# A message-passing network of eight layers: nine message slots, three-tile loads and a third PSUM bank

### What does this kernel compute?

```python
# second graph layer (relations, 8 heads of 32), shortened
h_all = einsum('nf,rof->rno', x, W)                 # 8 relations
h_src = h_all[edge_type, src]
w = exp(scores - amax[dst])                         # 8 weights per edge
w = w / segment_sum(w, dst)[dst]
out = segment_sum(h_src * w[..., None], dst)
...
# last graph layer (2 heads of 128), shortened
e = concat([cos(rel_t * Wt + bt), msg]) @ We
key_j = k[src] + e
alpha = einsum('ehc,ehc->eh', q[dst], key_j) / sqrt(128)
alpha = exp(alpha - segment_max(alpha, dst)[dst])
alpha = alpha / segment_sum(alpha, dst)[dst]
out = segment_sum((v[src] + e) * alpha[..., None], dst) + (x @ Wskip + bskip)
```

### What does the change do?

Both sum loops get nine slots for one-hots and messages, in memory of their own or of buffers that are free by then. The second graph layer now builds one-hots, weights and messages for three tiles in one instruction each, from three-tile loads into eight buffers, with its VectorE and SyncE parts in straight-line code. The passes of TensorE's and ScalarE's loops grow from 6 to 18 tiles, the first 18 being straight-line; TensorE loads a window number for each of those and for every sixth tile of the others. In the last graph layer's first loop, edge vectors and queries rotate over three banks each instead of two.

```diff
+        LONG = 18
+        def long_tiles(eng, body, first, count, rest=0):
+            for b in range(LONG):
+                body(first, b)
+            with eng.Fori(first + 1, first + count // LONG) as i:
+                for b in range(LONG):
+                    body(i, b)
+            for b in range(rest):
+                body(first + count // LONG, b)
+        def long_tile(i, b, lag=0):
+            if isinstance(i, int) and not 0 <= i * LONG + b - lag < T:
+                return None
+            return i * LONG + (b - lag), (b - lag) % LONG
...
-        def onehots_of(dve, t, b):
-            return dve.tensor_tensor(oh[:, b:b + 3, :], iota[:, 0:P].unsqueeze(1).broadcast_to((128, 3, P)),
+        def onehots_of(dve, to, t, b):
+            return dve.tensor_tensor(to[:, b:b + 3, :], iota[:, 0:P].unsqueeze(1).broadcast_to((128, 3, P)),
                                      srt[:, ds(t, 3), DLOC - 1].unsqueeze(2).broadcast_to((128, 3, P)), ALU.is_equal)
...
                     windows[0] = pe.value_load(widi[0:1, ds(tile[1], 1)], min_val=0, max_val=512 * 8 ** U)
+                w = pe.scalar_reg_alu(ALU.logical_shift_right, windows[0], 3 * k) if k else windows[0]
+                return pe.snap(pe.scalar_reg_alu(ALU.bitwise_and, w, 7 * 512), min_val=0, max_val=(W - 1) * 512)
+        def long_window(pe, i, b, lag):
+            if tile := long_tile(i, b, lag):
+                k = 0 if isinstance(i, int) else b % U
+                if k == 0:
+                    windows[0] = pe.value_load(widi[0:1, ds(tile[0], 1)], min_val=0, max_val=512 * 8 ** U)
                 w = pe.scalar_reg_alu(ALU.logical_shift_right, windows[0], 3 * k) if k else windows[0]
...
         hbuf = G1.work(P, 2 * W * (C + NH), u=2, w=W)
+        hx_at = G1.at
         hx = G1.work(128, U * (C + NH), u=U)
         sums_at = G1.at
-        msg1 = G1.work(128, 3 * (C + 8), u=3)
+        G1.work(128, 3 * (C + 8))
+        SLOTS = 9
+        msg1 = G1.work(128, SLOTS * (C + 8), at=hbuf_at + T * NH, u=SLOTS)
+        oh1 = G1.work(128, SLOTS * P, at=hbuf_at + T * NH + SLOTS * (C + 8), u=SLOTS)
         acc1 = G1.work(P, W * (C + 8))
...
         wt_at, wn_at = places[2]["WT"][0], places[2]["Wn"][0]
+        ROWS_B = 8
+        back = G1.work(128, ROWS_B * 3 * C, at=wn_at, b=ROWS_B)
         sc1 = G1.work(128, T * 9, at=wt_at, t=T)
...
                 sp.wait_ge(sem(f"stored{b}"), stored("l1s", T // U))
-            sp.wait_ge(sem("l1s_kept"), T)
-            def load(i, b):
-                i, t, s = tile_at(i, b)
-                wait_over(sp, "l1m_messages", t - U + 1)
-                sp.dma_start(hx[:, s, 0:C], he_tab[ds(t, 1), :, :].rearrange("a p c -> p (a c)")).then_inc(sem(f"rows_loaded{s}"), 16)
-            tiles(sp, load)
+            wait_empty(sp, "amax0")
+            for k in range(T // 3):
+                if k >= ROWS_B:
+                    sp.wait_ge(sem("l1m_messages"), 3 * (k - ROWS_B) + 3)
+                sp.dma_start(back[:, k % ROWS_B, :].rearrange("p (t c) -> p t c", t=3),
+                             he_tab[3 * k:3 * k + 3].rearrange("t p c -> p t c")).then_inc(sem(f"rows_loaded{k % ROWS_B}"), 16)
...
             def body(i, b):
-                w = window_of(pe, i, b, 1)
-                if tile := tile_at(i, b, 1):
-                    _, t, s = tile
+                w = long_window(pe, i, b, 1)
+                if tile := long_tile(i, b, 1):
+                    t, s = tile
                     pe.wait_ge(sem("l1m_messages"), t + 1)
                     pe.wait_ge(sem("l1m_weights"), t + 1)
-                    add_up(pe, "l1m", w, oh[:, s % 3, :], msg1[:, s % 3, :], C + 8)
-            tiles(pe, body, 1)
+                    add_up(pe, "l1m", w, oh1[:, s % SLOTS, :], msg1[:, s % SLOTS, :], C + 8)
+            long_tiles(pe, body, 0, T, 1)
             close_sums(pe, "l1m", C + 8)
...
             def append(i, b):
-                _, t, s = tile_at(i, b)
-                wait_over(act, "l1m_product", t - 2)
-                act.activation(msg1[:, s % 3, C:C + 8], wt8[:, ds(t, 1), :].rearrange("p a h -> p (a h)"), ACT.Copy)\
-                    .then_inc(sem("l1m_weights"), 1)
-            tiles(act, append)
+                t, s = long_tile(i, b)
+                if s % 3 == 0:
+                    s %= SLOTS
+                    wait_over(act, "l1m_product", t - SLOTS + 3)
+                    act.activation(msg1[:, s:s + 3, C:C + 8], wt8[:, ds(t, 3), :], ACT.Copy).then_inc(sem("l1m_weights"), 3)
+            for b in range(U):
+                act.wait_ge(sem(f"stored{b}"), stored("l1s", T // U))
+            long_tiles(act, append, 0, T)
             take_sums(act, "l1m", acc1, C + 8)
...
-            def body(i, b):
-                if tile := tile_at(i, b):
-                    i0, t, s = tile
-                    wait_over(dve, "l1m_product", t - 2)
-                    onehot_of(dve, t, s % 3)
-                    dve.wait_ge(sem(f"rows_loaded{s}"), (i0 + 1) * 16)
-                    w8 = wt8[:, ds(t, 1), :].rearrange("p a h -> p (a h)")
-                    dve.tensor_tensor(msg1[:, s % 3, 0:C].rearrange("p (h d) -> p h d", h=NH),
-                                      hx[:, s, 0:C].rearrange("p (h d) -> p h d", h=NH),
-                                      w8.unsqueeze(2).broadcast_to((128, NH, HD)), ALU.mult).then_inc(sem("l1m_messages"), 1)
-            tiles(dve, body)
+            for b in range(U):
+                dve.wait_ge(sem(f"stored{b}"), stored("l1s", T // U))
+            for k in range(T // 3):
+                t, b = 3 * k, 3 * k % SLOTS
+                wait_over(dve, "l1m_product", t - SLOTS + 3)
+                onehots_of(dve, oh1, t, b)
+                dve.wait_ge(sem(f"rows_loaded{k % ROWS_B}"), 16 * (k // ROWS_B + 1))
+                dve.tensor_tensor(msg1[:, b:b + 3, 0:C].rearrange("p u (h d) -> p u h d", h=NH),
+                                  back[:, k % ROWS_B, :].rearrange("p (u h d) -> p u h d", u=3, h=NH),
+                                  wt8[:, t:t + 3, :].unsqueeze(3).broadcast_to((128, 3, NH, HD)), ALU.mult)\
+                    .then_inc(sem("l1m_messages"), 3)
             dve.wait_ge(sem("l1m_taken"), W)
...
         acc3 = G3.work(P, W * 258)
-        msg3 = G3.work(128, U * (C + 2), u=U)
+        oh3 = G3.work(128, SLOTS * P, u=SLOTS)
+        msg3 = G3.work(128, SLOTS * (C + 2), at=kvb_at, u=SLOTS)
         CUT = 15
...
                     pe.wait_ge(sem("l3_copied"), t + 1)
-                    wait_over(pe, "l3_scored", t - 1)
-                    pe.matmul(PS[2 + s % 2][:, 0:C], encT[:, s // 2, 128 * (s % 2):128 * (s % 2) + 128], we[:, 0, :], start=True, stop=False)
-                    pe.matmul(PS[2 + s % 2][:, 0:C], em[:, s // 2, 128 * (s % 2):128 * (s % 2) + 128], we[:, 1, :], start=False, stop=True)
-                    pe.matmul(PS[4 + s % 2][:, 0:C], ohT[:, s % 2, :], qn_any[:, ds(pe.scalar_reg_alu(ALU.logical_shift_right, w, 1), C)], start=True, stop=True)\
+                    wait_over(pe, "l3_scored", t - 2)
+                    pe.matmul(PS[2 + s % 3][:, 0:C], encT[:, s // 2, 128 * (s % 2):128 * (s % 2) + 128], we[:, 0, :], start=True, stop=False)
+                    pe.matmul(PS[2 + s % 3][:, 0:C], em[:, s // 2, 128 * (s % 2):128 * (s % 2) + 128], we[:, 1, :], start=False, stop=True)
+                    pe.matmul(PS[5 + s % 3][:, 0:C], ohT[:, s % 2, :], qn_any[:, ds(pe.scalar_reg_alu(ALU.logical_shift_right, w, 1), C)], start=True, stop=True)\
                         .then_inc(sem("l3_vectors"), 1)
...
             def sums(i, b):
-                w = window_of(pe, i, b, 1)
-                if tile := tile_at(i, b, 1):
-                    _, t, s = tile
+                w = long_window(pe, i, b, 1)
+                if tile := long_tile(i, b, 1):
+                    t, s = tile
                     pe.wait_ge(sem("l3m_messages"), t + 1)
                     pe.wait_ge(sem("l3m_weights"), t + 1)
-                    add_up(pe, "l3m", w, oh[:, s, :], msg3[:, s, :], C + 2)
-            tiles(pe, sums, 1)
+                    add_up(pe, "l3m", w, oh3[:, s % SLOTS, :], msg3[:, s % SLOTS, :], C + 2)
+            long_tiles(pe, sums, 0, T, 1)
             close_sums(pe, "l3m", 258)
...
             def weigh(i, b):
-                _, t, s = tile_at(i, b)
+                t, s = long_tile(i, b)
                 if s % 3 == 0:
-                    wait_over(act, "l3m_product", t - 3)
+                    s %= SLOTS
+                    wait_over(act, "l3m_product", t - SLOTS + 3)
                     act.activation(msg3[:, s:s + 3, C:C + 2], sc3[:, ds(t, 3), :], ACT.Copy).then_inc(sem("l3m_weights"), 3)
-            tiles(act, weigh)
+            long_tiles(act, weigh, 0, T)
             take_sums(act, "l3m", acc3, 258)
...
                     dve.wait_ge(sem("l3_vectors"), t3 + 1)
-                    e = PS[2 + s3 % 2][:, 0:C]
+                    e = PS[2 + s3 % 3][:, 0:C]
```

(18 more changed lines are left out.)

### Where does the old version spend its time?

One profiled execution on the slowest core, in us unless ns is written; L12 is line 12 of the kernel. 1 busy time (PEld: TensorE's weight loads), 2 busy tenths in 40 slices (PEclk: granted clock), 3 DMA queues, 4 the chain that ended last, 5 costly groups with the idle time before them and its releaser, 6 DMA issues.

```text
span 2193.0 us, 35581 instructions
## 1 busy us (share of the span) xinstructions
PE 1750.8 (80%) x7078; PEld 1191.1 (54%) x7079; DVE 1187.1 (54%) x3956; ACT 560.5 (26%) x1943; POOL 618.2 (28%) x659
## 2 busy tenths in 40 slices
PE   3677777777879987777748687999999999967779
PEld 3323333333557864444424365768887777643357
DVE  8785555555222215555578763011543888776653
ACT  4002222222333332222322232121532111110021
POOL 0017777777100025555300000000002555520000
PEclk7559999999979885555569988998999999989989
DMA  4016666666510145555426422110644778971300
GB/s 178 0 30 171 171 169 171 169 170 170 161 77 1 49 142 171 155 153 154 123 59 179 135 101 110 68 63 1 219 141 134 239 242 276 302 222 79 115 1 12
DMA packets 174436, 289.82 MB, mean 132 GB/s; under 512 B 24788, under 2 KB 138087, under 8 KB 171561
## 3 DMA queue, kind: packets, MB, share of 16 engines
q1 hardware_dynamic: 135494, 166.19, 22.9%
q0 software_dynamic: 38880, 122.88, 20.1%
HBM read 229.14 MB, written 59.83 MB: 132 GB/s over the span
## 4 chain that ended last, share of the span: by engine, by line
PE 57%; issue 14%; DVE 11%; POOL 9%; DMA 4%; ACT 3%; DVEq 1%; SPq 0%; POOLq 0%; ACTq 0%
PE PSUM L775 15%; PE PSUM L753 11%; POOL arena_gnn L896 5%; PE PSUM L1421 5%; PE PSUM L849 4%; POOL arena_gnn L907 4%; PE PSUM L1976 4%; PE PSUM L1428 3%; PE PSUM L1978 3%; PE PSUM L1977 3%; DMA arena_gnn<-xn_tab,arena_gnn 3%; DVE arena_gnn L1565 2%; PE PSUM L1971 1%; DVE arena_gnn L2074 1%; PE PSUM L723 1%
## 5 line engine op out<-in xcount | busy, mean ns | idle before, releaser
L804 POOL DMA_INDIRECT arena_gnn<-kv_tab,idx_src x162 | 153.1, 945 | 714.7 <-DMA kv_tab<-arena_gnn 596.4
L804 POOL DMA_INDIRECT arena_gnn<-h_tab,idx_hs x162 | 153.9, 950 | 362.2 <-DMA h_tab<-arena_gnn 246.0
L849 PE MATMUL PSUM<-arena_gnn,oh 128*125 128x264 f32 (+1 forms) x648 | 193.2, 434 | 56.5 <-DVE arena_gnn L2074 29.8
L775 PE MATMUL PSUM<-arena_ffn 128*125 128x256 f32 (+1 forms) x1080 | 234.9, 376 | 1.1 <-ACT arena_ffn L762 1.1
L775 PEld LDWEIGHTS PSUM<-arena_ffn 128*125 128x125 f32 x1080 | 202.2, 194 | 31.7 <-ACT arena_ffn L762 2.1
L896 POOL DMA_INDIRECT arena_gnn<-in_blob_dram,idx_src x162 | 153.8, 950 | 197.0 <-DVE typ L615 146.6
L931 PE MATMUL PSUM<-arena_gnn 128*128 128x256 f32 x324 | 113.5, 432 | 111.4 <-ACT arena_gnn L966 111.1
L849 PEld LDWEIGHTS PSUM<-arena_gnn,oh 128*125 128x125 f32 x648 | 96.8, 189 | 152.8 <-issue 152.8
L907 POOL DMA_INDIRECT arena_gnn<-xn_tab,arena_gnn x162 | 153.3, 946 | 49.4 <-issue 49.4
L849 PE MATMUL PSUM<-arena_gnn 128*125 128x512 f32 x324 | 166.0, 594 | 0.0
L1421 PE MATMUL PSUM<-arena_gnn,arena_ffn 125*128 x324 | 110.5, 445 | 67.0 <-issue 64.4
(11 more groups left out here) (357 smaller groups left out, 3400.1 us busy)
## 6 DMA issues: line engine op xcount, KB each, us to landing
he_tab<-arena_gnn SPq DMA_DIRECT2D x162, 128.0 KB, 1.9
arena_gnn<-he_tab SPq DMA_DIRECT2D x162, 128.0 KB, 2.1
arena_ffn<-in_blob_dram SPq DMA_DIRECT2D x10, 2048.0 KB, 11.7
msg_tab<-arena_ffn SPq DMA_DIRECT2D x162, 64.0 KB, 1.6
arena_gnn<-since_tab SPq DMA_DIRECT2D x27, 384.0 KB, 4.1
enc_tab<-arena_gnn SPq DMA_DIRECT2D x27, 384.0 KB, 2.8
arena_gnn<-msg_tab SPq DMA_DIRECT2D x81, 128.0 KB
arena_gnn<-enc_tab SPq DMA_DIRECT2D x81, 128.0 KB
```

The lines of the kernel that those rows point to most:

```text
L775: ins = pe.matmul(bank(stage, v)[0:P, 0:n], a[:, k, P * v:P * v + P], w[:, k, :], start=k == 0, stop=k == K - 1 and bias is None)
L804: pool.indirect_dma_start(buf[:, b, :], None, table, bass.IndirectOffsetOnAxis(ap=idx[:, t:t + 1], axis=0)).then_inc(sem(f"gathered{b}"), 16)
L849: pe.matmul(PSUM[0:P, ds(w, n)], onehot, part, start=False, stop=False).then_inc(sem(loop + "_product"), 1)
```

### What were the times without the change?

| what | value |
| --- | --- |
| time, median of 3 | 2199.77 us (2188.25 to 2200.7) |
| profiled execution | 2194.76 us, span 2193.0 us |
| TensorE busy (share of the span) | 1750.8 us (80%) |
| VectorE busy | 1187.1 us (54%) |
| second graph layer's sum loop, first to last matmul of L849 | 1131.67 to 1251.2 us |
| last graph layer's first loop, first to last load of L1976 | 1680.1 to 1950.1 us |
| last graph layer's sum loop, first to last matmul of L849 | 1974.24 to 2098.6 us |
| three one-hots in one instruction, L824 | 550 ns |
| three tiles of messages in one instruction, L2074 | 951 ns |
| one one-hot, L819, and one tile of messages, L1565, in the sum loop | 284 ns and 418 ns |
| DMA busy from 1690 to 1820 us, and from 1830 to 1950 us | 0.78 and 0.93 |

### Did it help?

The kernel now needs 1.2% less time.

| | kernel before | changed kernel |
| --- | --- | --- |
| time, median (4 runs each) | 2194.56 us (2188.25 to 2200.7) | 2168.89 us (2166.1 to 2173.25) |
| ratio | 1 | 0.9883 (95% interval 0.9851 to 0.9915) |
| span of the profiled execution | 2193.0 us | 2164.3 us |

The account below looks back on a forecast made before the run. The prediction took TensorE's own sequence to bound the sum loops at 110 us each with nine slots, and credited the third bank 7 us: 2199.8 - 24 - 7 = 2169 us, range 2150 to 2192.

Parts of the forecast that it names:

- With two batches the stop is passed on between TensorE and VectorE: Sum loops before the change: VectorE waits for the product, then TensorE for VectorE; both engines idle a fifth in the second layer.
- With nine slots TensorE's own sequence remains, 11.4 us for 18 tiles: Both sum loops: VectorE runs ahead; 15 x 0.52 us, one return at 1.46 us, two window loads at 1.05 us each.
- the 1 us to close: End of each sum loop: 1 us added after eight passes of 91 us and first tiles of about 18 us.
- The loops save 15 and 9 us: Sum loops at 110 us each: 15 us saved in the last layer, 9 us in the second, 24 us together.
- The first 18 tiles cost about 18 us: Straight-line start of each sum loop, each tile with a window load: about 18 us.
- The other way that the prediction named: Longer bodies make every window load or return cost 1.46 us, more at returns: about 2210 us; slower by over 1% 0.07.
- The wider loads do not bind: Second layer's sum loop: three-tile loads set no limit, as DMA was 58% busy at 171 GB/s.
- The third bank brings 7 us: Last layer's first loop: TensorE starts without the score of two tiles back; 7 us credited of 12.9 us of stops.
- VectorE needs 0.55 + 0.95 = 1.5 us for three tiles: Sum loops: VectorE's own time without the passed-on stop, 1.5 us for three tiles, 81 us for 162.

### Why was the prediction right in its time and wrong in one term?

The main cause of the measured gain of 25.7 us is the third batch of three slots in the two sum loops. With six slots instead of nine, and all else of the change kept, the kernel took 2191.9 us against 2169.8 us for one with nine slots beside it (and two banks in the first loop), and the two loops took 119.4 and 121.5 us instead of 110.0 each: 20.9 of the 23.0 us that the loops gained. The third batch was taken away from the changed kernel; it was never given to the kernel before alone.

- "With two batches the stop is passed on between TensorE and VectorE": right. In the last layer's sum loop TensorE's waits for messages went from 29.8 to 9.3 us with the change, and stood at 22.1 us with six slots. In the second layer the same sum reads 16.8 us with six slots and with nine, since it also counts stops for window loads; there the starts show it: with six slots every six tiles have a stop of 0.9 us in which nothing is loaded, and with nine it is gone.
- "With nine slots TensorE's own sequence remains, 11.4 us for 18 tiles": right, 11.64 us. The return took 1.51 us (1.46 forecast), the window load without return 1.17 us (1.05 estimated). The forecast of 110 us for each loop met 110.0 and 110.0 us between first and last weight load, which is closer than its terms: the eight passes took 93.1 us (91 forecast), the first 18 tiles 16.9 us (18), and the 1 us to close lies behind the last weight load.
- "The loops save 15 and 9 us": measured 14.1 and 8.9 us. The second layer pays a part back ahead of its loop: 1.7 us more up to its first tile, of which 0.65 us are the first messages, which now come three at a time (1.65 instead of 1.0 us after VectorE starts).
- "The first 18 tiles cost about 18 us": right in size (16.9 us up to the eighteenth). The other way that the prediction named, every window load or return at 1.46 us or more, did not come: these tiles stood 0.96 to 0.98 us apart. These loads are a real cost of the change: with windows packed there too the kernel took 2154.4 us against 2169.8 us for the two-bank run beside it, and each loop 7.2 us less.
- "The wider loads do not bind": right: in the second layer transfers stayed at 0.58 busy, and no wait of VectorE for them is listed.
- "The third bank brings 7 us": this step failed. A third PSUM bank for edge vectors and queries in the last layer's first loop was to take off half of TensorE's stops there. With two banks again the kernel took 2169.8 us, ratio 0.9873 (0.9855 to 0.9891) to the kernel before, where the changed kernel has 0.9883; the loop took 271.3 us against 268.8 us, inside the 268.8 to 272.9 us of four kernels with three banks. Reading half of a 12.9 us sum of stops as a gain was wrong, because the stop was not the last one in its step: the wait before the next transpose, for VectorE's one-hot, rose from 12.1 to 25.0 us. That wait wasn't the last one either: with the one-hot written ahead of the adds it fell to 13.2 us and the loop still took 269.1 us. What holds the loop is only partly settled. Moving the window load behind issued matmuls took 3.9 us off it, and one more transfer of 64 KB a tile put 19.1 us on it; so both TensorE's sequence and the transfers have a part in its pace, and a bank eases neither. Which of them ends last in a step stays open.

That the predicted 2169 us and the measured 2168.9 us agree so closely is luck. The gain was forecast as 31 us and is 25.7 us (18.6 to 32.7 by the interval). The profiles give 22.5 us to the code that was changed: 23.0 us in the sum loops and 1.2 us around the first loop, less the 1.7 us. The sum started from 2199.8 us, while the kernel before has a median of 2194.6 us with one more run, and this 5 us hides most of the 6 us that the bank did not bring. Beside the experiments the kernel before had medians of 2199.4 us (10 runs) and 2195.7 us (7 runs), so its own time is not known to better than a few microseconds.

One length in the prediction is too long without having mattered. "VectorE needs 0.55 + 0.95 = 1.5 us for three tiles" adds two records that overlap: back to back, three tiles of one-hots and messages start 1.33 us apart (1126.38, 1127.71 and 1129.04 us in the changed kernel).

The profile's end of a matmul is no measurement: the Trainium skill, page "Perfetto Trace Analysis", section "Tensor Engine Instruction (MATMUL, LD_WEIGHTS)", says that the profiler computes it from the size of the instruction. By that rule starts should carry the reading and not durations, and the traces agree: with the windows packed no matmul of the sum is listed under 378 ns, while 11 of them ran within 2 us, 0.18 us apart.

### What carries over to other kernels?

Where two engines hand batches to each other and the consumer stops for its own loop or register work, two batches turn each such stop into a wait of both, and a third one leaves the slower engine's own sequence as the only limit (here 20.9 us over two loops of 162 tiles). Then count what that sequence does per pass: a return and a register load each cost it, and straight-line code that loads a register for every tile gives back nearly all that the longer pass saves: with passes of six tiles each loop would have taken 110.7 us by an estimate from rows, against 110.0 us. A stop listed ahead of one instruction is a gain only if no other wait of the same step, and no transfer, ends within the same time.

### What did the runs show of the hardware?

- Where every tile has a register load, a load costs TensorE more than its own record of 0.30 us (299 ns median): fourteen fewer took 7.3 us off a loop, 0.52 us each on average. At full clock a tile took 0.96 to 0.98 us with it and 0.36 us without. The half clock hid it in part: at a granted clock of 0.50 (1.2 GHz) a tile took 0.97 us with it and 0.73 us without.
- Behind five tiles without loads in the straight-line pass the same load cost nothing that shows: one started at 1962.5 us, and the 2 us ahead of 1962.8 us and the 2 us behind it hold 11 matmuls each. In the loop, where tiles without loads stand ahead of it as well, a load alone still took 1.17 us from tile to tile, and a load with a return 1.51 us.
- Tiles in the straight-line pass without loads followed each other at 0.36 us at full clock (11 matmuls in 2 us), tiles of the same form in the loop at 0.51 to 0.54 us with 0.22 us "issue" between the weight loads. I had taken 0.52 us for the time of the matmuls. No run took the loop's register work apart, so what makes the difference stays open.
- Three one-hots in one VectorE instruction show 0.55 us against 3 x 0.284 us singly, three tiles of messages 0.95 us against 3 x 0.418 us. These records overlap; by starts, back to back, three tiles took 1.33 us in wide instructions and 1.6 us singly (1130.67, 1131.21 and 1131.74 us in the kernel before). The Trainium skill, page "Perfetto Trace Analysis", section "DVE / Act Engine Instruction (TENSOR_ADD, Activation, etc)", tells of a fixed cost per instruction that weighs most on small operands; the trace agrees, with about 0.3 us saved on three tiles. No run took the wide instructions away alone. At 0.53 us a tile VectorE would need 86 us for the 162 tiles of the second layer, less than the 110 us of its loop, so by this estimate they were not what made it faster.
